# Block attention and gated FFN with LayerNorms: casts held to the pace of the FFN's weight tiles, and another order in the fill

## The diff under test

The FFN starts at slot 67, and block 0 has 65 slots. Casts up to tile 88 are issued as before; each later one waits for a number of FFN tiles done, `paced(n)`, one per 2.4 tiles. 140 tiles are cast ahead in block 0; the other 52 are cast into the ring once and again into `wc` during block 1; nothing is stored from the ring and block 1 loads all from `wc`. In the fill TensorE does the projection first in a slot, and the first subchunk's projections go through three PSUM banks; the projection weights are loaded in three parts. The LayerNorms 2 and 3 of the last subchunk of a block are done within two or three slots, those of other subchunks as before. The last LayerNorm's eight parts (`FINISH_IN`) are spread over six slots, which get 24 gate and up tiles together. ScalarE's and VectorE's loops follow suit.

```diff
-G0 = 71
 GRP = 192
 GU = 2 * NHT
-WSLOTS = GRP // 3
+SLOTS = (65, 64, 64, 64)
+STARTS = [67 + sum(SLOTS[:w]) for w in range(NW + 1)]
+G0 = STARTS[0]
+TAIL = STARTS[NW]
 GU_SLOTS = 39
+FINISH_IN = {2: (0,), 3: (1,), 4: (2, 3), 5: (4,), 6: (5, 6), 7: (7,)}
+FINISH_TILES = 24
+STORE_IN = {5: 0, 6: 1, 8: 2, 9: 3}
 FIRST = -2 * STEPS
...
-FINISH_IN = {2: (0,), 3: (1, 2), 4: (3, 4), 5: (5, 6), 6: (7,)}
-
-PRECAST = 127
-UNSTORED = 40
+EDGE = SPW * STEPS
+WE = EDGE - 1
+
+PRECAST = 140
+LEAD = 88
...
-def subchunk(g, k):
+STAGES = {"sq1": 0, "ao": 1, "sq3": 1, "st1": 1, "st3": 2, "msqA": 2, "rstdA": 3, "norm3": 3, "norm1": 4,
+          "sq2": 4, "st2": 5, "msqB": 5, "rstdB": 6, "norm2": 6}
+BEFORE_FIRST = dict(STAGES, st3=1, msqA=1, rstdA=1, norm3=1, sq2=2, st2=2, msqB=2, rstdB=2, norm2=2)
+BEFORE_LATER = dict(STAGES, st3=1, msqA=2, rstdA=2, norm3=2, sq2=2, st2=3, msqB=3, rstdB=3, norm2=3)
...
 def direct(w, i):
 
-    return i >= PRECAST if w == 0 else w == 1 and i >= GRP - UNSTORED
-
-
-def stored(w, i):
-    return direct(w, i) and (w == 1 or i < GRP - UNSTORED)
+    return w == 0 and i >= PRECAST
+
+def paced(n):
+
+    if n < PRECAST:
+        return 12 * (n - LEAD) // 5
+    return GRP + 2 + 12 * (n - PRECAST) // 5
+
+
+def slot_of(n):
+
+    w, i = divmod(n, GRP)
+    return STARTS[w] + max(m for m in range(SLOTS[w]) if first_group(w, m) <= i)
 
 
...
 def pool_order():
 
     order = []
     for s in range(XR, NS):
-        order.append((8 * s - 22, "x", s))
-    for n in range(PRECAST):
-        order.append((n / 1.1 - 10 if n < 90 else G0 + 2 + (n - 90) / 1.6, "cast", n))
-    for g in range(G0, G0 + 2 * WSLOTS):
-        for _, w, i in groups_of(g):
-            if direct(w, i):
-                order.append((g - 1, "direct", GRP * w + i))
-    casts = max(t for t, kind, _ in order if kind == "cast")
-    loads = min(t for t, kind, _ in order if kind == "direct")
-    assert casts <= loads, (casts, loads)
+        order.append((8 * s - 20, "x", s))
+    for n in range(GRP):
+        order.append((min(n / 1.1 - 7, G0) if n <= LEAD else slot_of(max(1, paced(n))), "cast", n))
+    for i in range(PRECAST, GRP):
+        order.append((slot_of(i - RING) + 0.5, "direct", i))
     return [(kind, n) for _, kind, n in sorted(order)]
...
+    def qkv_bank(c, k):
+
+        return (qps, fps[2], fps[3])[k % 3 if c == 0 else 0].ap()
...
             load_x(0)
-            p.dma_start(out=wqkv_sb.ap(), in_=wqkv_d).then_inc(sem["wqkv_in"], 16)
+            p.dma_start(out=ind_sb.ap(), in_=ind_d).then_inc(sem["ind_in"], 16)
+            p.dma_start(out=wqkv_sb.ap()[:, 0:16 * 128], in_=wqkv_d[:, 0:16 * 128]).then_inc(sem["wk_in"], 16)
+            p.dma_start(out=wqkv_sb.ap()[:, 16 * 128:32 * 128], in_=wqkv_d[:, 16 * 128:32 * 128]
+                        ).then_inc(sem["wq_in"], 16)
+            p.dma_start(out=wqkv_sb.ap()[:, 32 * 128:48 * 128], in_=wqkv_d[:, 32 * 128:48 * 128]
+                        ).then_inc(sem["wv_in"], 16)
+            load_x(1)
+            p.dma_start(out=ident_sb.ap(), in_=ident_d).then_inc(sem["ident_in"], 16)
             p.dma_start(out=wout_sb.ap(), in_=wout_d).then_inc(sem["wout_in"], 16)
-            p.dma_start(out=ident_sb.ap(), in_=ident_d).then_inc(sem["ident_in"], 16)
-            p.dma_start(out=ind_sb.ap(), in_=ind_d).then_inc(sem["ind_in"], 16)
-            for s in range(1, XR):
+            for s in range(2, XR):
                 load_x(s)
             for kind, n in pool_order():
                 if kind == "x":
                 if kind == "direct":
                     b = n % RING
                     p.wait_ge(sem["ffn_mm"], n - RING + 1)
-                    if store_count(n):
-                        p.wait_ge(sem[f"w_out{b}"], 16 * store_count(n))
                     p.dma_start(out=w_sb[b].ap(), in_=w_source(n % GRP)).then_inc(sem[f"w_cast{b}"], 16)
                     continue
                 b = n % CAST_SEMS
+                if n > LEAD:
+                    p.wait_ge(sem["ffn_mm"], max(1, paced(n)))
                 if n >= CAST_SEMS:
                     p.wait_ge(sem[f"cast{b}"], 16 * (n // CAST_SEMS))
                 p.dma_start(out=wc[n * 128:(n + 1) * 128, :], in_=w_source(n)
                             ).then_inc(sem[f"cast{b}"], 16)
             for b in range(CAST_SEMS):
-                p.wait_ge(sem[f"cast{b}"], 16 * len(range(b, PRECAST, CAST_SEMS)))
+                p.wait_ge(sem[f"cast{b}"], 16 * len(range(b, GRP, CAST_SEMS)))
             for b in range(XR):
                 p.wait_ge(sem[f"x_in{b}"], 16 * len(range(b, NS, XR)))
             for b in range(RING):
...
-                if store_count(n):
-                    s.wait_ge(sem[f"w_out{b}"], 16 * store_count(n))
-                if w == 0:
+                if w == (0 if i < PRECAST else 1):
                     s.wait_ge(sem[f"cast{i % CAST_SEMS}"], 16 * (i // CAST_SEMS + 1))
-                elif w == 1 and stored(0, i):
-                    s.wait_ge(sem[f"w_out{i % RING}"], 16 * (store_count(i) + 1))
-                elif w == 2 and stored(1, i):
-                    s.wait_ge(sem[f"w_out{(GRP + i) % RING}"], 16 * (store_count(GRP + i) + 1))
                 s.dma_start(out=w_sb[b].ap(), in_=wc[i * 128:(i + 1) * 128, :]
...
-                if g - 1 >= G1 and 0 <= g - 2 < NG:
+                late = chunk_in(g, "st3") is not None and closes(chunk_in(g, "st3"))
+                if g < G0:
+                    if 0 <= s + 1 < NS:
+                        qkv(s + 1, k)
+                    if 0 <= g - 1 < G1:
+                        sum_z(g - 1)
+                    stats_in(g, "st1", "A", 1)
+                    if g == EDGE + 1:
+                        context(g - 2)
+                    stats_in(g, "st3", "A", 3)
+                    stats_in(g, "st2", "B", 2)
+                    if 0 <= g - 2 and g != EDGE + 1:
+                        context(g - 2)
+                    continue
+                if G0 < g < NG + 2:
                     context(g - 2)
                 for p, w, i in groups_of(g):
                     if p == 0:
                         ffn(w, i)
-                stats_in(g)
-                if 0 <= g - 1 < G1:
-                    sum_z(g - 1)
-                if g - 1 < G1 and 0 <= g - 2:
+                if g == G0:
                     context(g - 2)
-                if 0 <= s + 1 < NS:
+                stats_in(g, "st1", "A", 1)
+                if not late:
+                    stats_in(g, "st3", "A", 3)
+                stats_in(g, "st2", "B", 2)
+                if s + 1 < NS:
                     qkv(s + 1, k)
                 for p, w, i in groups_of(g):
                     if p >= 1:
                         ffn(w, i)
-                if g == G0 + NW * WSLOTS:
+                if late:
+                    stats_in(g, "st3", "A", 3)
+                if g == TAIL:
                     y2_stats(NW - 1, NDT - 1)
 
         @block.scalar
```

More of the change, by code:

```diff
@@ L26 @@
 INV = 1.0 / D
-G0 = 71
 GRP = 192
 GU = 2 * NHT
-WSLOTS = GRP // 3
+SLOTS = (65, 64, 64, 64)
+STARTS = [67 + sum(SLOTS[:w]) for w in range(NW + 1)]
+G0 = STARTS[0]
+TAIL = STARTS[NW]
 GU_SLOTS = 39
+FINISH_IN = {2: (0,), 3: (1,), 4: (2, 3), 5: (4,), 6: (5, 6), 7: (7,)}
+FINISH_TILES = 24
+STORE_IN = {5: 0, 6: 1, 8: 2, 9: 3}
 FIRST = -2 * STEPS
-END = G0 + NW * WSLOTS + 13
+END = TAIL + 13
 RING = 5
@@ L46, with first_group @@
 G2 = (G1 + 3) // 4 * 4
-FINISH_IN = {2: (0,), 3: (1, 2), 4: (3, 4), 5: (5, 6), 6: (7,)}
-PRECAST = 127
-UNSTORED = 40
+EDGE = SPW * STEPS
+WE = EDGE - 1
+PRECAST = 140
+LEAD = 88
 def window_slot(g):
[L56 to L65, removed]
+    w = sum(g >= start for start in STARTS) - 1
+    return w, g - STARTS[w]
+def first_group(w, m):
+    if m > GU_SLOTS:
+        return GU + (m - GU_SLOTS) * (GRP - GU) // (SLOTS[w] - GU_SLOTS)
+    heavy = sum(q in FINISH_IN for q in range(m))
+    share = GU - FINISH_TILES
+    plain = GU_SLOTS - len(FINISH_IN)
+    return heavy * FINISH_TILES // len(FINISH_IN) + (m - heavy) * share // plain
+assert first_group(1, max(FINISH_IN) + 1) <= 32
 def groups_of(g):
     w, m = window_slot(g)
[L70 to L79, removed]
+    if not 0 <= w < NW:
+        return []
+    lo = first_group(w, m)
+    return [(i - lo, w, i) for i in range(lo, first_group(w, m + 1))]
 def es_buffer(g):
@@ L99, in parts_of @@
     if kind == "B":
-        return [(2, c, 0)]
+        return [(2, c, 1)]
     return [(ln, d, at) for ln, d, at in ((1, c + 3, 0), (3, c, 1)) if 0 <= d < NS]
@@ L119, in stat_order, with closes, chunk_in @@
     return phase, part
-def subchunk(g, k):
-    s, at = divmod(g, STEPS)
-    return s - 1 if at == k and s - 1 >= -3 and s - 1 < NS else None
-def direct(w, i):
-    return i >= PRECAST if w == 0 else w == 1 and i >= GRP - UNSTORED
-def stored(w, i):
-    return direct(w, i) and (w == 1 or i < GRP - UNSTORED)
+STAGES = {"sq1": 0, "ao": 1, "sq3": 1, "st1": 1, "st3": 2, "msqA": 2, "rstdA": 3, "norm3": 3, "norm1": 4,
```

(150 more changed lines are left out.)

## The program it belongs to

```python
def attn(x, Wqkv, bqkv, Wout, bout):      # x (4, 4096, 2048) = 32 heads c of 64
    xc = x.reshape(N, Ls, 32, 64)
    q, k, v = split(einsum('nlck,cki->nlci', xc, Wqkv) + bqkv)
    scores = einsum('nlcd,nled->nldce', q, k) / 64 ** 0.5   # per token and per d: 32 x 32
    attn = softmax(scores, axis=-1)
    ctx = einsum('nldcm,nlcd->nldm', attn, v).transpose(0, 1, 3, 2)
    return (einsum('nlck,ko->nlco', ctx, Wout) + bout).reshape(N, Ls, 2048)
def ffn(x, w_gate, w_up, w_down):         # hidden size 8192
    return (silu(x @ w_gate.T) * (x @ w_up.T)) @ w_down.T
x = x + layernorm(attn(layernorm(x)))
x = x + layernorm(ffn(layernorm(x)))
```

## Where the time went without the edit

| what | value |
|---|---|
| time, median of 3 runs | 3662.63 us |
| the profiled execution's own time | 3658.62 us |
| its span on the slowest core | 3657.1 us |
| TensorE matmul busy | 3338.5 us (91%) |
| VectorE busy | 2533.2 us (69%) |
| ScalarE busy | 1900.3 us (52%) |
| software DMA queue (casts, GpSimd) | 131.70 MB, 27.9% |
| hardware DMA queue (SyncE) | 415.37 MB, 36.8% |

### Its profile

The page is one execution under the profiler, slowest core; times in us unless marked ns, Lnnn a source line. Parts: engine busy times, 40 slices in busy tenths (PEclk is TensorE's granted clock), DMA queues, the critical chain, the costliest instruction groups (busy, mean ns, idle before and its releaser), DMA issues.

```text
span 3657.1 us, 57112 instructions; the slowest of 8 cores (3643.3 to 3657.1 us)
## 1 busy us (share of the span) xinstructions
PE 3338.5 (91%) x19492; PEld 1588.4 (43%) x19800; DVE 2533.2 (69%) x2870; ACT 1900.3 (52%) x2298; POOL 140.9 (4%) x272
## 2 busy tenths in 40 slices
PE   5777778889998998999999998999999999999996
PEld 4555533334443443444444433444444444444442
DVE  6888867668887789888888779888888532221002
ACT  6888845456664555666665554666655322222100
POOL 1111100000001100000000100000000000000000
PEclk9898889999999999999999999999999999999998
DMA  9999998884479874444446994444443465445444
GB/s 116 114 115 116 114 161 167 166 167 139 139 171 208 138 158 147 146 136 139 141 134 158 218 241 147 145 140 139 136 136 124 141 190 182 155 150 155 149 146 138
DMA packets 161036, 550.74 MB, mean 151 GB/s; under 512 B 17208, under 2 KB 17232, under 8 KB 160624
## 3 DMA queue, kind: packets, MB, share of 16 engines
q1 hardware_dynamic: 122256, 415.37, 36.8%
q0 software_dynamic: 38496, 131.70, 27.9%
HBM read 619.40 MB, written 125.83 MB: 204 GB/s over the span
## 4 chain that ended last, share of the span: by engine, by line
PE 62%; DMA 27%; DVE 5%; issue 3%; ACT 1%; POOL 0%; DVEq 0%; SPq 0%; ACTq 0%; POOLq 0%
PE fps L430 41%; PE fps L451 15%; DMA wc<-wgH 13%; DMA w_sb<-wc 6%; DMA w_sb<-wdH 4%; DMA wc<-w_sb 4%; PE cps L495 2%; DVE es_sb L803 2%; PE sps L549 1%; PE qps L526 1%; ACT es_sb L711 1%; DVE zs_sb L784 1%; DVE zs_sb L781 1%; PE qps L538 1%; PE qps L532 1%
## 5 line engine op out<-in xcount | busy, mean ns | idle before, releaser
L430 PE MATMUL fps<-xn_sb,w_sb 128*128 128x512 bf16 x7989 | 1817.1, 383 | 71.0 <-DMA w_sb<-wc 57.0
L430 PEld LDWEIGHTS fps<-xn_sb,w_sb 128*128 128x128 bf16 x8192 | 788.5, 99 | 1044.6 <-issue 148.9
L451 PE MATMUL fps<-gated_sb,w_sb 128*128 128x512 bf16 x3992 | 909.5, 381 | 31.0 <-DMA w_sb<-wdH 23.5
L711 ACT ACTIVATE es_sb<-es_sb 128x4096 bf16<-128x4096 bf16 x238 | 858.0, 3605 | 0.5 <-DVE es_sb L773 0.4
L451 PEld LDWEIGHTS fps<-gated_sb,w_sb 128*128 128x128 bf16 x4096 | 391.6, 98 | 513.6 <-issue 66.1
L773 DVE TENSOR_TENSOR es_sb<-q_sb,kd_sb 128x4096 bf16<-128x4096 bf16 x238 | 543.6, 2285 | 45.7 <-PE cps L495 41.6
L803 DVE TENSOR_TENSOR es_sb<-es_sb,u_sb 128x4096 bf16<-128x4096 bf16 x238 | 545.5, 2292 | 25.5 <-DVE u_sb L799 0.9
L590 ACT ACTIVATE e_sb<-fps 128x512 f32<-128x512 f32 x256 | 152.3, 595 | 759.0 <-PE fps L430 758.6
L814 DVE TENSOR_TENSOR m_sb<-m_sb,fps 128x512 bf16<-128x512 bf16 x256 | 175.1, 684 | 426.7 <-ACT m_sb L604 426.6
L784 DVE TENSOR_TENSOR zs_sb<-zs_sb 128x1024 bf16<-128x1024 bf16 x558 | 262.1, 470 | 58.7 <-DVE zs_sb L781 0.5
L495 PE MATMUL cps<-es_sb,wout_sb 128*64 128x512 bf16 x1164 | 184.6, 414 | 116.7 <-DVE es_sb L803 85.8
(11 more groups left out here) (72 smaller groups left out, 1909.3 us busy)
## 6 DMA issues: line engine op xcount, KB each, us to landing
w_sb<-wc SPq DMA_DIRECT2D x663, 512.0 KB, 3.6
w_sb<-wdH POOLq DMA_DIRECT2D x104, 512.0 KB, 11.2
wc<-w_sb SPq DMA_DIRECT2D x65, 512.0 KB, 11.2
wc<-wgH POOLq DMA_DIRECT2D x64, 512.0 KB, 20.3
wc<-wuH POOLq DMA_DIRECT2D x63, 512.0 KB, 20.3
yT<-gated_sb SPq DMA_DIRECT2D x16, 1024.0 KB, 7.0
xs_sb<-xH POOLq DMA_DIRECT2D x32, 256.0 KB, 8.2
x2w<-xs_sb SPq DMA_DIRECT2D x32, 256.0 KB, 4.8
```

The lines of the kernel that those rows point to most:

```text
L430: mm = t.matmul(out=fps[(i + 2) % 4].ap(), lhsT=w_sb[n % RING].ap()[:, ft * 128:(ft + 1) * 128], rhs=xn2_sb[w % 2].ap()[:, ft * W:(ft + 1) ...
L451: mm = t.matmul(out=fps[2 + dt % 2].ap(), lhsT=w_sb[n % RING].ap()[:, sh * 128:(sh + 1) * 128], rhs=gated[:, h * W:(h + 1) * W], start=(h ...
L711: a.activation(out=es, in_=es, func=AF.Exp, scale=0.125).then_inc(sem["exp_done"], 1)
```

## Expected

Attention-only fill and FFN start set the gain; afterwards TensorE works nearly without a break. Terms -17 - 8 - 15 - 40 + 10 + 5 - 8 = -73 us gave 3590 us, range 3550 to 3640.

## Timing with the edit

Change in run time: -3.3%.

| kernel | ratio to the kernel before | 95% interval |
|---|---|---|
| changed, first chip | 0.9671 | 0.9654 to 0.9688 |
| changed, beside the last experiment | 0.9699 | 0.9677 to 0.9722 |

On the first chip the changed kernel took 3540.66, 3541.58 and 3544.50 us, against 3659.53 to 3663.56 us before: 3.3% faster, about 120 us. Three of its six runs there, the profiled one among them, had cores at a lower granted clock and took 4056 to 4095 us; they are left out, and of the profiled run core 3 is read, whose die was at 0.98 (span 3539.3 us, clock 0.977), and set against core 3 of before (3650.4 us, 0.972).

The account below looks back on a forecast made before the run.

Parts of the forecast that it names:

- attention moved under the FFN: Attention of the four slots taken from the fill: 2 us of TensorE each under the FFN, leaving net -17 us.
- The casts' term: Start of the FFN, 500 to 700 us: 51 us lost, of which casts one per 2.4 tiles return 40.
- The order in the fill: Fill: projection first in a slot ends ScalarE's waits for query projections, 0.25 us per slot, -15 us.
- The shorter fill: Before the FFN: four slots fewer take away 25 us, first exp about 8 us earlier.
- The casts left over at the FFN's start: FFN's start: some of the first 89 casts still run after the shorter fill, +10 us.
- Blocks 1 and 2: After the FFN's start stage: +5 us for 52 casts in block 1, -8 for block edges and direct loads gone.
- The strongest rival: Both paced stretches: DMA above 0.95, late loads, half of 51 us back, about 3655 us; within 2% had 0.49.

Follow-up runs that it names:

- the last experiment: The changed kernel with TensorE's projection last in the slots before 64: ratio 0.9703 to the kernel before.

## Review

### Why the time fell more than forecast

**The main cause: casts that no longer crowd the weight loads when the FFN starts.** Holding the casts to one per 2.4 finished tiles, and nothing else, took the old kernel to 0.983 of its time (62 us), and its gate and up stage of block 0, from the first FFN matmul to the first down matmul, from 581.2 to 511.0 us on core 3; taking that wait out of the changed kernel brought it back to 0.9952, with the stage at 612.1 us. With up to four casts in flight a 512 KB weight load landed after 23.5 us; paced, after 5.3. The pace alone is thus over half of the change's 3.0 to 3.3%. The rest of the new transfer plan brought the old kernel to 0.9777; what remains lies in the fill, the slots and the LayerNorms.

**Where the sum missed.** The forecast of -73 us falls into three parts. Ahead of the FFN it counted -48 (25 for four slots, 8 for an earlier first exp, 15 for the order in a slot), and core 3 measured -22.0. In block 0 it counted -22 (-40 for the pace, +10 for casts left over, +8 for attention moved under the FFN), and measured -56.8 in the gate and up stage. For everything later it counted -3, and measured -33.1. So the first part was too large and the other two too small, and these outweighed it. The kernels' times lie about 120 us apart, and the 3541.58 us measured are 8 us under the range given.

**The casts' term was mis-sized.** The prediction counted 51 us lost at 500 to 700 us and let the pace return 40 of it. The loss begins with the stage and runs on to 900 us: from 480 us core 3 of before got through 482 matmuls in 120 us and then 422, 493 and 515 per 100 us, where 554 is the full rate, 415 short, at 100 / 554 = 0.18 us each 75 us. With the pace alone it got through 647, 552, 555 and 548, 25 short. The 390 between them are 70 us, the 70.2 us by which the stage fell; those two traces are from different chips, and on one chip the whole kernel gained 62. The forecast took 530 as the full rate, from core 4, whose records hold 530 matmuls against 540 weight loads; that did no harm, as counting 406 and 422 against 554 on core 3 gives 51 us for the same two windows. What made the term too small is that it left out the time before and behind these windows, and that the pace returned nearly all of the loss and not four fifths.

**The order in the fill: wrong in direction, and without effect on the time.** The projection first in a slot was to save 15 us. Slots 3 to 63 took 378.3 us with it against 368.5 before, and 365.8 with the old order in the changed kernel. The projection at a slot's head waits for ScalarE's copy of the one before (47.9 us for keys in the fill) and holds back the softmax sums behind it: ScalarE waited 17.0 us for them, and 3.3 us with the old order. In the time it does not show: with the old order the FFN began 8.3 us earlier as a mean over the cores, block 0 ended within 0.3 us of the same moment, and the two ratios, 0.9703 and 0.9699, are the same.

**The shorter fill: right direction, too large a term.** The first exp came 5.9 us earlier (8 forecast). Squeezing the LayerNorms into slots 65 and 66, for which the prediction had no term, stretched slots 63 to 67 from 27.7 to 36.4 us, but is what allows the FFN at slot 67. Part of the earlier start reaches the end of block 0. The kernel before with only the new transfers began the FFN at 489.4 us and ended block 0 at 1278.7 (means over the cores), the changed kernel at 456.5 and 1258.5: 32.9 us earlier at the start, 20.2 at the end. No run changed the shorter fill alone, and these two are from different chips, so this is a reading and not shown. The 2 us of TensorE for a slot of attention under the FFN was a fair estimate: block 2 of before, with 57 such slots, is 114.0 us longer than block 3, which has none.

**The casts left over at the FFN's start were foreseen.** +10 us was forecast for a shorter fill that runs into them. How much they cost the changed kernel in all was not measured alone; the 8.3 us of earlier start that the old order brings were given back to them, as TensorE's waits for weight loads on one core rose from 3.9 to 14.0 us.

**Blocks 1 and 2 were mis-sized.** A net -3 us was forecast for everything later: +5 for the 52 casts in block 1, -8 for block edges and direct loads. Block 0's down stage, block 1 and block 2 fell by 5.8, 20.1 and 7.2 us. The transfer plan alone took 16.5 us out of block 1, and 14.0 against the pace alone on the same chip: TensorE had waited 14.3 us for tiles cast straight into the ring, and with the 52 paced casts in their place it waited for no load there. The block edges are read from the traces only, no run changed them alone. TensorE's wait for the context in block 2 of before and of the changed kernel (core 3):

```profile
PE cps L495 <- DVE es_sb L807: 15.9, 8, 7.4
```

```profile
PE cps L511 <- DVE es_sb L856: 5.5, 8, 1.1
```

The longest single wait fell from 7.4 to 1.1 us. In before it ended at 2248.3 us, behind a weighing of the scores that VectorE reached late, since from 2232.5 to 2238.1 us it did two parts of the last LayerNorm first. Block 2 gained 7.2 us although it has 60 slots of attention in place of 57. With the transfers alone changed it kept its 784.2 us and these waits, so its gain is that of the new slots and LayerNorms. Of these, the squeezed LayerNorms and the spread last LayerNorm were not told apart.

**The strongest rival came only in a small part.** It held that DMA engines above 0.95 through both paced stretches would make loads late and give half of the 51 us back. In the first stretch they were 0.96 to 0.93 busy at 600 to 900 us of the changed kernel, a load landed in 7.2 us, and TensorE did 554, 551 and 554 matmuls per 100 us:

```profile
700.00:800.00 100.00, 99.35 (x551) 1.00 0.95 191
800.00:900.00 100.00, 100.00 (x554) 1.00 0.93 192
...
w_sb<-wc SPq DMA_DIRECT2D x75, 512.0 KB, 7.2
```

In the second stretch, at 1300 to 1500 us, they were 1.00 and 0.87 busy, a load landed in 10.7 us, and TensorE waited 6.7 us for loads in block 1, up to 5.2 at once. That is the rival's mechanism, at a few us.

Transfers from SyncE and GpSimd did not stay apart: with up to four of GpSimd's casts in flight, a load issued by SyncE landed after 23.5 us in place of 5.3. The Trainium skill, on the page "DMA: Bandwidth & Descriptors", section "Issuing engines are not separate DMA queues", says that transfers run on the same 16 DMA engines and interleave whoever started them; the trace agrees. Waiting was not the whole loss either: at 480 to 600 us core 3 of before fell 183 matmuls short, 33 us, but waited 23.6 us for weights, and its granted clock was 0.92 there and 1.00 with the pace. So part of the 70.2 us is matmuls at the lower level (1.2 of 2.4 GHz). The Trainium skill, on the page "TensorE: Matmul & The Clock Gate", section "HAM oscillation", describes a loop whose DMA waits bring TensorE's clock down again; the trace agrees in direction.

### What to carry to other kernels

A background stream that shares the DMA engines with just-in-time loads should be fed by a counter of the foreground's progress, not by the order of a queue: here a DMA share of 0.93 to 0.96 did no harm with about one cast at a time, and 0.94 with up to four in flight did. Before shortening a lead-in, look at what sets its end; where the DMA engines are full until after the consumer starts, an earlier start may be given back in waits. Count the loss of a stage over the whole of it, not over the windows that look worst.

### What the runs showed of the hardware

A busy DMA share is no measure of bytes moved: at 480 to 600 us it was 0.94 at 169 GB/s with crowded casts, 0.78 at 181 GB/s with the pace alone, and 0.97 at 191 GB/s in the changed kernel. The software queue's time for a MB varies with it, and crowding does not explain it by itself: 53.3% of 120 us for 7.94 MB, 8.1 us per MB, with casts up to four deep; 33.3% for 6.47 MB, 6.2 us per MB, with the pace alone; but 48.7% of 300 us for 17.43 MB, 8.4 us per MB, at 600 to 900 us of the changed kernel, where the casts are paced as well. What sets it was not found.

In the pair with the projection first and last, the granted clock in the fill (60 to 400 us) was 0.84 to 0.86 on all eight cores with it first, and 0.88 to 0.90 on seven with it last. The eighth, core 3, stayed at 0.85 and began the FFN at 457.3 us, 7 to 13 us behind the others of its run, and still ended block 0 with them. In the other run with the projection last core 4 did the same (clock 0.84, FFN at 459.1 us). Why one core differs was not found.
